# Sparse attention of a two-block image transformer: tiles of 128 tokens instead of pairs of 49-token images

### What does this kernel compute?

```python
k_keep = max(1, int(N * SPARSITY_RATIO))             # 49 * 0.5 -> 24
qkv = (x @ qkv_w.T + qkv_b).reshape(B, N, 3, NUM_HEADS, HEAD_DIM)
...
scores = jnp.einsum('bhnd,bhmd->bhnm', q, k) * scale
thresh = jax.lax.top_k(scores, k_keep)[0][..., -1:]
scores = jnp.where(scores >= thresh, scores, -jnp.inf)
probs = jax.nn.softmax(scores, axis=-1)
out = jnp.einsum('bhnm,bhmd->bhnd', probs, v)
...
return out @ proj_w.T + proj_b
```

### What was edited?

The attention goes over 25 tiles of 128 consecutive tokens. A tile holds rows of up to four images, so its score product is made in parts of 32 rows, each with one image or two: the queries are laid out with 32 zero columns between images, and in a part that holds a border the products of both images are added. The key blocks are in a ring of four images and are made for the next tile after the row maxima of the present one have been subtracted on GpSimd (`lower`), which lets ScalarE take one exponential for the tile. Values are projected per image, twice, onto both halves of the partitions. The heads come out already transposed, three parts of 32 rows to each half, with the sums from products with a block of ones; VectorE divides them into `at1`. All query and key projections lie in the stage before, and the copy of the tokens is gone. All loops are unrolled.

```diff
--- before.py
+++ after.py
...
+QSTRIDE = SEQ + 32
...
-            if c in self.late:
-                continue
...
-        act.wait_ge(self.lifted, (g + 1) * GROUP)
         for c in self.turns(g):
-            columns = slice((c * self.PER + 1) * SLOT, ((c + 1) * self.PER + 1) * SLOT)
-            by_image = lambda x, h: x[:, h, columns].rearrange("q (i k) -> q i k", k=SLOT)[:, :, 0:SEQ]
-            for h in range(2):
-                act.activation(by_image(m.xs, h), m.xt[:, h, c * self.N:(c + 1) * self.N]
-                               .rearrange("q (i k) -> q i k", k=SEQ), ACT.Copy)
-            for o in range(4) if c not in self.late else ():
+            at = QSTRIDE - SEQ + c * self.PER * QSTRIDE
+            for o in range(4):
                 act.wait_ge(self.ready, 4 * c + o + 1)
-                act.activation(by_image(m.qt if o < 2 else m.kt, o % 2),
-                               m.bank[o][0:DH, 0:self.N].rearrange("q (i k) -> q i k", k=SEQ),
-                               ACT.Identity, bias=self.bias[:, o:o + 1]).then_inc(self.out, 1)
+                if o < 2:
+                    out = m.q1[:, o, at:at + self.PER * QSTRIDE].rearrange("q (i k) -> q i k", k=QSTRIDE)[:, :, 0:SEQ]
+                    got = m.bank[o][0:DH, 0:self.N].rearrange("q (i k) -> q i k", k=SEQ)
+                else:
+                    out, got = m.k1[:, o - 2, c * self.N:(c + 1) * self.N], m.bank[o][0:DH, 0:self.N]
+                act.activation(out, got, ACT.Identity, bias=self.bias[:, o:o + 1]).then_inc(self.out, 1)
...
-class LateProjection:
...
+def images_of(t):
+    return range(t * P // SEQ, min(IMAGES, -(-(t + 1) * P // SEQ)))
+def first_tile(a):
+    return a * SEQ // P
+def last_tile(a):
+    return ((a + 1) * SEQ - 1) // P
...
+class SparseAttention:
+    NH, HB = HEADS, HEADS // 2
+    KEYS = HB * SEQ
+    PART = 32
+    K_RING, V_RING = 4, 7
...
+    def scores(self, pe, t):
+        m, KEYS, PART = self.m, self.KEYS, self.PART
+        pe.wait_ge(self.k_blocks, images_of(t)[-1] + 1)
+        if t >= 2:
+            pe.wait_ge(self.scores_out, t - 1)
+        parts = range(-(-(min(TOKENS, (t + 1) * P) - t * P) // PART))
+        of = [range((t * P + g * PART) // SEQ, min(IMAGES, -(-(t * P + (g + 1) * PART) // SEQ))) for g in parts]
+        for c in range(2):
+            for n in range(2):
+                for g in parts:
+                    if n < len(of[g]):
+                        a = of[g][n]
+                        at = PART + a * QSTRIDE + t * P + g * PART - a * SEQ
+                        mm = pe.matmul(self.S[t % 2][c][g * PART:(g + 1) * PART, 0:KEYS], m.q1[:, c, at:at + PART],
+                                       self.kb[:, a % self.K_RING, c, :], start=(n == 0), stop=(n == len(of[g]) - 1))
+        mm.then_inc(self.scores_ready, 1)
+    def values(self, pe, a):
+        m = self.m
+        if a:
+            pe.wait_ge(self.v_blocks, a)
+        wv = m.w_qkv1[:, :, 2 * D:3 * D]
+        for c in range(2):
+            for e in range(2):
+                mm = pe.matmul(self.V[e * SLOT:(e + 1) * SLOT, 0:D], m.xt[:, c, a * SEQ:a * SEQ + SLOT], wv[:, c, :],
+                               start=(c == 0), stop=(c == 1))
+        mm.then_inc(self.v_ready, 1)
+    def turn_probs(self, pe, t):
+        pe.wait_ge(self.kept_ready, t + 1)
+        if t:
+            pe.wait_ge(self.probs_out, t)
+        for j in range(self.HB):
+            mm = pe.transpose(self.PT[j // 4][:, (j % 4) * P:(j % 4 + 1) * P],
+                              self.kept[t % 2][:, 2 * j:2 * j + 2, :].rearrange("q h k -> q (h k)"), self.m.ident[:, :])
+        mm.then_inc(self.probs_turned, 1)
+    def heads(self, pe, t):
+        PART = self.PART
+        pe.wait_ge(self.probs_out, t + 1)
+        pe.wait_ge(self.v_blocks, images_of(t)[-1] + 1)
+        if t:
+            pe.wait_ge(self.heads_out, t)
+        for c in range(2):
+            for jj in range(3):
+                mm = pe.matmul(self.O[jj * PART:(jj + 1) * PART, (2 + c) * P:(3 + c) * P], self.ones_block,
+                               self.pt[:, 3 * c + jj, :], start=True, stop=True)
+        for a in images_of(t):
+            lo, hi = max(0, a * SEQ - t * P), min(P, (a + 1) * SEQ - t * P)
+            for c in range(2):
+                for jj in range(3):
+                    mm = pe.matmul(self.O[jj * PART:(jj + 1) * PART, c * P + lo:c * P + hi],
+                                   self.vb[:, a % self.V_RING, 3 * c + jj, :], self.pt[:, 3 * c + jj, lo:hi],
+                                   start=True, stop=True)
+        mm.then_inc(self.heads_ready, 1)
+    def block(self, pool, a):
+        m = self.m
+        if a >= self.K_RING:
+            pool.wait_ge(self.scores_ready, last_tile(a - self.K_RING) + 1)
+        for c in range(2):
+            ins = pool.tensor_tensor(self.kb[:, a % self.K_RING, c, :].rearrange("q (h k) -> q h k", h=self.HB),
+                                     m.k1[:, c, a * SEQ:(a + 1) * SEQ].unsqueeze(1).broadcast_to([DH, self.HB, SEQ]),
+                                     m.head_mask[:, :].unsqueeze(2).broadcast_to([DH, self.HB, SEQ]), ALU.mult)
+        ins.then_inc(self.k_blocks, 1)
...
+    def lower(self, pool, t):
+        pool.wait_ge(self.top1, 2 * t + 2)
+        if t >= 2:
+            pool.wait_ge(self.kept_ready, t - 1)
+        pool.tensor_tensor(self.ex[t % 2], self.sc[t % 2], self.top_a[t % 2][:, :, 0:1].broadcast_to([P, self.NH, SEQ]),
+                           ALU.subtract).then_inc(self.lowered, 1)
+    def keep(self, pool, t):
+        pool.wait_ge(self.masked, t + 1)
+        pool.wait_ge(self.exp_ready, t + 1)
+        if t >= 2:
+            pool.wait_ge(self.probs_turned, t - 1)
+        pool.tensor_tensor(self.kept[t % 2][:, :, 0:SEQ], self.ex[t % 2], self.mask[t % 2], ALU.mult).then_inc(self.kept_ready, 1)
...
+    def select(self, dve, t):
...
+        dve.wait_ge(self.scores_out, t + 1).then_inc(self.passed, 1)
+        if t >= 2:
+            dve.wait_ge(self.lowered, t - 1)
+        for n in range(2):
+            largest(self.top_a[u], self.sc[u], n, self.top1)
+        for n in range(2):
+            dve.wait_ge(self.top1, 2 * t + n + 1).then_inc(self.passed, 1)
+            without(self.top_a[u], self.sc[u], n, self.rest1)
+        for n in range(2):
+            dve.wait_ge(self.rest1, 2 * t + n + 1).then_inc(self.passed, 1)
+            largest(self.top_b, self.work, n, self.top2)
+        for n in range(2):
+            dve.wait_ge(self.top2, 2 * t + n + 1).then_inc(self.passed, 1)
+            without(self.top_b, self.work, n, self.rest2)
+        for n in range(2):
+            dve.wait_ge(self.rest2, 2 * t + n + 1).then_inc(self.passed, 1)
+            largest(self.top_c, self.work, n, self.top3)
+        dve.wait_ge(self.top3, 2 * t + 2)
+        if t >= 2:
+            dve.wait_ge(self.kept_ready, t - 1)
+        dve.tensor_tensor(self.mask[u], self.sc[u], self.top_c[:, :, 7:8].broadcast_to([P, self.NH, SEQ]), ALU.is_ge)\
+            .then_inc(self.masked, 1)
+    def divide(self, dve, t):
+        n = min(P, TOKENS - t * P)
+        O = self.O[0:DH, :].rearrange("q (z c n) -> q z c n", z=2, c=2)
+        dve.wait_ge(self.heads_ready, t + 1)
+        dve.reciprocal(self.rz[:, :, 0:n], O[:, 1, :, 0:n]).then_inc(self.inverse, 1)
+        dve.wait_ge(self.inverse, t + 1)
+        dve.tensor_tensor(self.m.at1[:, :, t * P:t * P + n], O[:, 0, :, 0:n], self.rz[:, :, 0:n], ALU.mult)\
+            .then_inc(self.heads_out, 1)
...
+    def lift_scores(self, act, t):
+        act.wait_ge(self.scores_ready, t + 1)
+        if t >= 2:
+            act.wait_ge(self.masked, t - 1)
+            act.wait_ge(self.lowered, t - 1)
+        for c in range(2):
+            ins = act.activation(self.sc[t % 2][:, c * self.HB:(c + 1) * self.HB, :],
+                                 self.S[t % 2][c][:, 0:self.KEYS].rearrange("q (h k) -> q h k", h=self.HB), ACT.Copy)
+        ins.then_inc(self.scores_out, 1)
+    def exps(self, act, t):
+        act.wait_ge(self.lowered, t + 1)
+        act.activation(self.ex[t % 2], self.ex[t % 2], ACT.Exp, scale=self.m.score_scale[:, 0:1]).then_inc(self.exp_ready, 1)
+    def spread_values(self, act, a):
+        act.wait_ge(self.v_ready, a + 1)
+        if a >= self.V_RING:
+            act.wait_ge(self.heads_ready, last_tile(a - self.V_RING) + 1)
+        for e in range(2):
+            q = slice(e * SLOT, (e + 1) * SLOT)
+            src = self.V[q, 0:D].rearrange("q (j e d) -> q j e d", j=self.HB, e=2)
+            ins = act.activation(self.vb[q, a % self.V_RING, :, e * HEAD:(e + 1) * HEAD], src[:, :, e, :], ACT.Copy)
+        ins.then_inc(self.v_blocks, 1)
+    def lift_probs(self, act, t):
+        act.wait_ge(self.probs_turned, t + 1)
+        act.wait_ge(self.heads_ready, t)
+        act.activation(self.pt[:, 0:4, :], self.PT[0][:, :].rearrange("q (j n) -> q j n", j=4), ACT.Copy)
```

(150 more changed lines are left out.)

205 lines of the change are left out of this document (removed).

### Where does the old version spend its time?

The page is one execution under the profiler, slowest core; times in us unless marked ns, Lnnn a source line. Parts: engine busy times, 40 slices in busy tenths (PEclk is TensorE's granted clock), DMA queues, the critical chain, the costliest instruction groups (busy, mean ns, idle before and its releaser), DMA issues. The chain is left out here.

```text
span 1873.4 us, 30399 instructions
## 1 busy us (share of the span) xinstructions
PE 1235.4 (66%) x7538; PEld 960.2 (51%) x7538; DVE 1048.3 (56%) x5410; ACT 545.2 (29%) x1632; POOL 645.7 (34%) x709
## 2 busy tenths in 40 slices
PE   3959986546478777026777617787778875139990
PEld 3935773335468777025576503454445574027660
DVE  4573555888883333353344376989999944501114
ACT  2614223400122222002222205566666612012220
POOL 1131030001766477237767701433343230230005
PEclk8979887566679878567888858567755576569995
DMA  8000101000226555434555452000000000043313
GB/s 265 1 1 22 47 1 53 0 1 5 76 73 185 158 159 151 164 98 125 141 163 175 146 158 65 1 1 1 1 1 1 1 1 1 19 136 88 112 43 113
DMA packets 119452, 138.20 MB, mean 74 GB/s; under 512 B 19204, under 2 KB 99972, under 8 KB 119332
## 3 DMA queue, kind: packets, MB, share of 16 engines
q1 hardware_dynamic: 98612, 93.59, 17.0%
q0 software_dynamic: 18976, 40.20, 7.1%
q10 hardware_dynamic: 1744, 2.92, 0.5%
HBM read 105.34 MB, written 31.31 MB: 73 GB/s over the span
## 5 line engine op out<-in xcount | busy, mean ns | idle before, releaser
L1423 PE MATMUL bank<-tail,ring 128*96 x900 | 159.3, 313 | 43.6 <-issue 41.4
L1384 POOL DMA_INDIRECT ring<-xn_rows,source x98 | 103.4, 1056 | 227.0 <-DVE source L1257 173.8
L1456 DVE COPY arena<-bank 96x256 f32 x225 | 94.7, 421 | 152.6 <-PE bank L1423 132.5
L1423 PE MATMUL bank<-arena,ring 96*128 x900 | 147.5, 312 | 37.1 <-issue 32.7
L1423 PEld LDWEIGHTS bank<-arena,ring 96*128 96x128 f32 x900 | 135.9, 226 | 41.4 <-issue 40.4
L1423 PEld LDWEIGHTS bank<-tail,ring 128*96 128x96 f32 x900 | 125.9, 190 | 51.4 <-issue 46.9
L1892 DVE MAX8 tail<-tail 128x8 f32<-128x49 f32 x1152 | 136.3, 192 | 23.3 <-ACT tail L1967 20.9
L1897 DVE MATCH_REPLACE8 tail<-tail 128x49 f32<-128x49 f32 x768 | 138.3, 190 | 0.0
L1456 DVE COPY tail<-bank 128x128 f32 x225 | 65.8, 292 | 127.1 <-PE bank L1423 117.1
L1404 PE MATMUL bank<-ident,ring 128*96 128x128 f32 (+1 forms) x294 | 72.1, 318 | 90.6 <-DMA ring<-hidden_rows,source 87.2
L1976 ACT ACTIVATE tail<-tail,a_shift,score_scale 128x49 f32<-128x49 f32 x384 | 125.9, 427 | 3.0 <-DVE a_shift L1908 3.0
(11 more groups left out here) (288 smaller groups left out, 2784.2 us busy)
## 6 DMA issues: line engine op xcount, KB each, us to landing
ring<-L_ffn_f_know SPq DMA_DIRECT2D x225, 96.0 KB
ring<-L_ffn_r_know SPq DMA_DIRECT2D x225, 96.0 KB
ring<-rk_parts SPq DMA_DIRECT2D x24, 384.0 KB, 3.7
arena<-L_ffn_w SPq DMA_DIRECT2D x16, 576.0 KB, 4.4
arena<-x SPq DMA_DIRECT2D x4, 1920.0 KB, 17.5
moe_in<-zeros SPq DMA_DIRECT2D x1, 3072.0 KB, 12.9
arena<-moe_in SPq DMA_DIRECT2D x8, 384.0 KB
moe_out<-arena POOLq DMA_DIRECT2D x8, 384.0 KB, 5.2
```

The costliest lines, as they stand in the source:

```text
L1384: pool.indirect_dma_start(out=self.x[:, t % X_RING, :], out_offset=None, in_=self.rows, in_offset=bass.IndirectOffsetOnAxis(ap=self.m.sour ...
L1423: mm = pe.matmul(m.bank[2 + s % 4][0:self.op, o * WINDOW:(o + 1) * WINDOW], self.w[:, s % W_RING, h, o * self.op:(o + 1) * self.op], self. ...
L1456: dve.tensor_copy(self.product_of[:, :, bass.ds(begins[s % LOADS], WINDOW)], m.bank[2 + s % 4][0:self.op, 0:self.oh * WINDOW].rearrange("q ...
```

### How fast was the old version?

| what | value |
|---|---|
| median of 3 runs | 1875.97 us (1873.67 to 1877.79) |
| profiled execution | 1875.14 us, span 1873.4 us |
| attention, 1169 to 1516 us: busy VectorE / TensorE / ScalarE / GpSimd | 321.28 / 274.53 / 208.34 / 128.42 us of 347 |
| granted TensorE clock in that stretch | 0.61 |
| first and last start of a max instruction | 1172.5 and 1499.0 us |
| lifting the scores, 128 x 294 | 408 ns mean |
| division: reciprocal of 128x12, product of 128x96 | 226 and 252 ns mean |
| product with a token tile of 96x192, 64 columns of the array, two records each | min 326, median 527, max 583 ns a record |

### What happened to the run time?

The edit cost 1.0% of the run time.

The changed kernel took 1899.99 us (median of 20 executions, 1887.4 to 1915.07) against 1881.76 us for the kernel before (20 executions, 1868.86 to 1895.59): 18 us slower, ratio 1.010 with a 95% interval of 1.0071 to 1.013. The profiled execution of the changed kernel is the longest of its 20, 1915.07 us with a span of 1913.3 us. Its first changed instruction in the stages at issue, a memset that clears the gaps in the buffers, starts at 1103.1 us, 15.5 us later than the one before (1087.6 us). The clearing itself became 1.5 us shorter, so at the last weighted sum of `combine_restored` (1163.5 us, before 1149.7 us) 13.8 us of it are left.

A forecast was written before the change was run, and what follows sets the result against it. It took a closed loop through four engines, not VectorE, as the bound: 25 rounds, 375 us against 328, plus about 8 less 2 in front, about 2 back, some 50 more, shaded for overlap: 1918 us, range 1855 to 1965.

The forecast's parts named there:

- the closed loop: In the attention, maxima, `lower`, key blocks, scores, heads and division follow one another through four engines: 13.3 to 17 us a turn.
- eight products at 0.78 us: Before the attention, eight key and query products, hidden until now, end the previous stage late: about 8 us.
- 2 for the copies that go: Before the attention, the missing token copies were to take 2 us off the late end of the stage.
- the period: One tile's turn in the attention: 13.3 us at the high clock to 17 at the low, about 15 mixed.
- Scores: TensorE's 12.8 score products a tile, four parts overlapping no better than two: 6.4 us low clock, 3.6 high.
- its mix: TensorE's clock in the attention, between low and high like the 0.61 of before, for a period of about 15 us.
- the way to the other side: Score parts run four at a time and the clock rises: scores 2.2 us, period 11.6, time 1845; chance of faster 0.24.
- The division: VectorE's division of the heads at the end of each tile: about 1.1 us with hand-overs.
- Heads: TensorE's 27 small products a tile, behind the scores, with 128-column ones among them: 2.3 to 3.1 us.
- 47 us for the attention: The attention's added time: 25 rounds make 375 us against 328 before.
- 2 back at the end: Heads no longer have to be turned back, which gives about 2 us back.
- shaded to 42: The whole sum, some 50 us more, was lowered a little for overlap.

### Why the kernel became slower, by about half of what was predicted

**The main cause of the 18 us is the moved projections.** The last twelve of 32 query and key products, which had been done inside the attention while VectorE was the bound, stand in the open at the end of the stage before it. With them left out the changed kernel took 1880.9 us, the same as the kernel before (ratio 1.0007, 0.9966 to 1.0048), and with them 1900.0 us. In the traces the stretch from the last weighted sum to the first max instruction grew from 22.8 to 44.2 us, and was 26.2 us without them. That their cost is not hidden behind the gain from fewer rounds is the work of the closed loop, told below.

The prediction had this mechanism but made it too small. It counted eight products at 0.78 us and called them 8 us (they are 6.2), less 2 for the copies that go.

- The 0.78 came from dividing a timeline row of four records, 1.56 us, by two, but four records are one product. At full clock a product takes 1.31 us: 16 records took 5.51 us in the kernel before and 32 took 10.77 us in the changed one, with ScalarE lifting a result every 1.32 us.
- It is twelve products that are exposed, not eight. The tokens are made ready in five groups, and the normalised rows of the fourth group, like those of the fifth, are written only behind the last group's sums, so the projections that wait for them are late as well. Twelve at 1.31 us are 15.7 us.
- From the first key block to the first max it is 9.0 us, before 5.8, since six block products and twelve score products now stand before it, where it was four and four: 3.2 us more.
- ScalarE's copies, which had ended 2.2 us after TensorE's last work, are gone.
- In the profiled execution the first products behind the last weighted sum ran at 1.2 GHz (granted clock 0.50 from 1172.5 to 1175.5 us), so that 32 records took 14.21 us and the next 32 took 10.77: 3.4 us, and these belong to that execution. In the kernel with the short reciprocal both groups took 10.77 us.

These make 15.7 + 3.2 - 2.2 + 3.4 = 20.1 us of the 21.4; 1.3 us are not assigned.

**The move alone costs less in the kernel before.** There it made the kernel 8 us slower (ratio 1.0058, 1.0026 to 1.0091): 14.1 us more in front, but the attention became 6.4 us shorter, because VectorE had waited 6.3 us in it for a TensorE loaded with the late products. The prediction called them hidden; they were nearly so. In the changed kernel no such payback shows: with the twelve products or without them its period is 13.2 or 13.1 us.

**The closed loop was right, and it is why 25 rounds instead of 32 saved nothing.** The prediction said that VectorE would no longer be the bound, because the key blocks of the next tile wait for the row maxima of the present one (behind `lower` on GpSimd), the scores wait for the blocks, the heads stand behind the scores on TensorE, and VectorE waits for the heads. With only the order of blocks and `lower` exchanged on GpSimd, the kernel took 1845.8 us instead of 1900.0, the period (the mean time from the division of one tile to that of the next) fell from 13.2 to 11.0 us, and VectorE's wait for heads from 56.1 to 3.6 us. As changed, the attention was 338.8 us from the first max to the last division, against 333.4 us before.

**The period was overestimated, 15 us for 13.2: scores and heads were put too high and the division too low.**

- Scores. The prediction took 0.5 us for each of 12.8 products at the lower clock, 6.4 us, and 3.6 at the higher, so about 5 in its mix. Its ground was that float32 products of two records would overlap two at a time in four parts as they had in two. They overlap four at a time: 14 products took 4.15 us at 1.2 GHz and 8 took 2.19 us when the others were left out. 320 products kept TensorE busy for 102.3 us (4.1 us a tile), and in each 0.49 us step four weight loads start where the kernel before has two. This was named as the way to the other side, together with a higher clock. The first half of it happened. As to the second, the granted clock over the attention was 0.73 where it had been 0.61, but not in the score phases: TensorE stood idle for 3.0 to 5.7 us ahead of four of them (those that start at 1238.46, 1253.25, 1308.44 and 1322.63 us) and then had a granted clock of 0.50 in each. In the kernel with the blocks ahead of `lower`, a phase of 12 products that followed the transposes at once (1306.39 to 1308.58 us) had 1.00 and took 2.2 us.
- The division. The prediction allowed 1.1 us with hand-overs; it took 2.14 us (1258.90 to 1261.04 us), since the reciprocal of 256 columns alone is 1.75 us. Reading it as a few hundred ns, as the reciprocal of 12 columns was (226 ns), left out that this instruction has a high price per column. With a reciprocal of 16 columns the kernel took 1868.5 us, 31.5 us less than with 256.
- Heads were estimated at 2.3 to 3.1 us and take 2.6 (1256.20 to 1258.8 us), but they begin under the last scores, and only 1.4 us of them stand behind these.

**The sum.** Predicted: 47 us for the attention, 6 in front, 2 back at the end, shaded to 42. Measured: 5.4 us for the attention, 21.4 in front and 0.7 back at the end in the two traces, 18 in the medians. The direction and the loop were right; the place of the loss was not. That the forecast of 1918 us came within 18 us is in part luck, since its attention was some 42 us too dear and its front 15 us too cheap. Two smaller slips stand in its sums: 32 pairs at its 10.1 us are 323 us and not 328, and its way to the other side gives 11.9 us by its own terms (6.3, 2.2, 2.3 and 1.1) and not 11.6.

### What carries over to other kernels?

Cutting the rounds of the bound engine pays only if the new period is still that engine's: list for each in-order queue what stands ahead of the instruction that feeds the next round, and walk the ring once with durations before trusting the count of rounds. Work that is hidden under a bound engine should stay there even when the code is reshaped, and before it is priced, count how many records of the profile make one product. Check the price per column of a slow instruction from two sizes instead of carrying over the time of a small one. And where parts of the array run side by side, count rounds and not products.

### What did the runs show of the hardware?

Reciprocal on VectorE, float32 out of PSUM: 12 columns took 225 ns (on 128 partitions), and on 96 partitions 16 columns 254 ns, 128 columns 954 ns and 256 columns 1754 ns. From 16 to 256 columns that is (1754 - 254) / 240 = 6.25 ns a column, where the product of 256 columns beside it took 415 ns in all. The Trainium skill, "VectorE: DVE Perf Modes", "First, the fixed hardware budget", says that Reciprocal is an iterative divide with a repeat count of 8; the high price per column agrees, though no run here shows the count.

```profile
L1876 DVE RECIPROCAL tail<-bank x25: 954/1754/1755, 1229.8 to 1546.5; 96x256 f32<-96x256 f32 x24, 96x128 f32<-96x128 f32 x1
```

This is the changed kernel's view of that line: shortest, median and longest in ns, first and last start, and forms.

Float32 products with stationary operands of 32 columns in four column parts of the array ran four at a time at 1.2 GHz (0.49 us for four records of 294 columns), and those of 64 columns two at a time (about 0.5 us for two records, at a granted clock of 0.53 to 0.59); the forecast had counted on two in both.
